# Statistics of x ahead of the weights, weight splits on ScalarE and GpSimd, and fewer taps in the first and last row

**Profiler page.** One profiled execution on the slowest core, in us unless ns is written; L12 is line 12 of the kernel. 1 busy time (PEld: TensorE's weight loads), 2 busy tenths in 40 slices (PEclk: granted clock), 3 DMA queues, 4 the chain that ended last, 5 costly groups with the idle time before them and its releaser, 6 DMA issues.

```text
span 4300.5 us, 114704 instructions
## 1 busy us (share of the span) xinstructions
PE 3960.3 (92%) x43854; PEld 3308.8 (77%) x43854; DVE 3925.5 (91%) x7376; ACT 3173.7 (74%) x5123; POOL 3523.1 (82%) x2566
## 2 busy tenths in 40 slices
PE   0289999999999999999999999999999999999996
PEld 0168888888888888888888888888888888888885
DVE  8889999999999999999999999999999999999991
ACT  0067778778777877877777787777778778777874
POOL 0168888888888888888888888888888888888885
PEclk9989999999999999999999999999999999999998
DMA  9301111111111111111111111111111111111101
GB/s 390 135 20 41 44 31 46 38 31 46 38 43 34 46 38 31 46 38 41 36 46 38 31 46 38 36 40 42 42 31 46 38 31 46 39 44 32 46 24 34
DMA packets 114795, 213.24 MB, mean 50 GB/s; under 512 B 19664, under 2 KB 86096, under 8 KB 111184
## 3 DMA queue, kind: packets, MB, share of 16 engines
q1 hardware_dynamic: 114256, 205.90, 15.3%
HBM read 155.50 MB, written 50.33 MB: 48 GB/s over the span
## 4 chain that ended last, share of the span: by engine, by line
PE 57%; POOL 23%; issue 14%; DVE 4%; DMA 1%; ACT 0%; POOLq 0%; SPq 0%; DVEq 0%; ACTq 0%
PE shared L1114 16%; PE shared L1158 14%; PE conv L1114 10%; POOL xt L383 4%; POOL L L424 4%; PE shared L1210 4%; POOL yboth L470 3%; PE ybank L1254 3%; PE ybank L1234 3%; POOL CE L415 3%; POOL Xboth L435 3%; POOL ylo L477 3%; PE shared L1200 2%; POOL R L401 2%; DVE yboth L783 2%
## 5 line engine op out<-in xcount | busy, mean ns | idle before, releaser
L401 POOL TENSOR_TENSOR R<-dAs,cst 128x1024 fp32r<-128x1024 f32 x384 | 782.2, 2037 | 267.9 <-PE shared L1210 228.0
L835 DVE SCALAR_TENSOR_TENSOR acc<-conv,wcv,acc 128x504 f32<-128x504 f32 x1152 | 823.4, 729 | 25.4 <-ACT acc L602 21.7
L839 DVE SCALAR_TENSOR_TENSOR acc<-conv,wcv,acc 128x504 f32<-128x504 f32 x1152 | 824.5, 734 | 11.4
L477 POOL TENSOR_TENSOR ylo<-yboth,yhi 128x768 fp32r<-128x768 f32 x256 | 474.4, 1853 | 160.1 <-ACT yhi L552 160.1
L470 POOL TENSOR_TENSOR yboth<-ya,yboth 128x512 f32<-128x512 f32 x384 | 494.8, 1289 | 52.6 <-ACT ya L543 48.2
L424 POOL TENSOR_TENSOR L<-L,G 128x512 f32<-128x512 f32 x384 | 492.4, 1289 | 16.3 <-ACT L L656 16.3
L1114 PE MATMUL conv<-xhi,win_lo 128*128 128x512 f32 (+1 forms) x1344 | 413.8, 416 | 57.5 <-DVE xlo L992 28.9
L552 ACT ACTIVATE yhi<-yboth 128x768 fp32r<-128x768 f32 x256 | 215.9, 844 | 306.3 <-PE shared L1158 289.1
L962 DVE TENSOR_TENSOR yboth<-ybank,Xboth 64x512 f32<-64x512 f32 (+1 forms) x576 | 396.0, 688 | 49.6 <-PE ybank L1254 37.7
L543 ACT ACTIVATE ya<-shared,bet,gam 128x512 f32<-128x512 f32 x384 | 300.2, 782 | 134.1 <-POOL yboth L470 85.6
L1114 PE MATMUL conv<-xlo,win_hi 128*128 128x512 f32 (+1 forms) x1344 | 389.2, 398 | 0.0
(11 more groups left out here) (131 smaller groups left out, 10241.2 us busy)
## 6 DMA issues: line engine op xcount, KB each, us to landing
xt<-in_x_channels_dram SPq DMA_DIRECT2D x64, 768.0 KB, 4.4
xres<-in_x_dram SPq DMA_DIRECT2D x512, 96.0 KB, 2.6
out_dram<-xres SPq DMA_DIRECT2D x512, 96.0 KB, 3.0
yboth<-in_x_channels_dram SPq DMA_DIRECT2D x8, 2048.0 KB, 9.8
acc<-in_x_channels_dram SPq DMA_DIRECT2D x8, 2048.0 KB, 9.8
Xboth<-in_x_channels_dram SPq DMA_DIRECT2D x8, 2048.0 KB, 9.8
yboth<-in_L_conv_W_in_dram SPq DMA_DIRECT2D x2, 790.0 KB, 9.0
Xboth<-in_W_out_dram SPq DMA_DIRECT2D x1, 1152.0 KB, 8.7
```

Of the source, the lines that this page charges most:

```text
L401: pool.tensor_tensor(R[:, :, :, :].rearrange("p s h l -> p (s h) l"), a, tri.unsqueeze(1).to_broadcast([128, 16, W]), ALU.mult).then_inc(s ...
L477: pool.tensor_tensor(ylo[:, p % 2], yz[:, :, 128 * p:128 * p + 128], yhi[:, p % 2].bitcast(F32), ALU.subtract).then_inc(sem["ylo"], 1)
L835: return dve.scalar_tensor_tensor(out=a[:, :, 1:W], in0=s3[:, :, 0:W - 1], scalar=weight(ky, 0), in1=a[:, :, 1:W], op0=ALU.mult, op1=ALU.add)
L839: return dve.scalar_tensor_tensor(out=a[:, :, 0:W - 1], in0=s3[:, :, 1:W], scalar=weight(ky, 2), in1=a[:, :, 0:W - 1], op0=ALU.mult, op1=A ...
```

**Old kernel.**

| what | value |
|---|---|
| time, median of 3 runs | 4304.25 us (4301.71 to 4314.41) |
| the profiled execution: time, span | 4302.28 us, 4300.5 us |
| mean granted TensorE clock | 0.991 |
| TensorE matmul busy | 3960.3 us, 92% |
| VectorE busy | 3925.5 us, 91% |
| GpSimd busy | 3523.1 us, 82% |
| ScalarE busy | 3173.7 us, 74% |
| chain that ended last, by engine | PE 57%, POOL 23%, issue 14%, DVE 4%, DMA 1% |

**Reference program.**

```python
def layer(x):                                   # x: (8, 64, 64, 384)
    v = group_norm(x, groups=32)                # mean and variance over H, W and 12 channels, per image
    zxbcdt = v.reshape(8, 4096, 384) @ W_in     # 384 -> 768 (z) + 768 + 32 (xBC) + 12 (dt)
    z, xBC, dt = split(zxbcdt)
    dt = softplus(dt + dt_bias)
    xBC = silu(conv3x3_depthwise(xBC, W_conv, padding="SAME") + b_conv)
    xi, Bm, Cm = split(xBC)                     # 12 heads of 64; 16 states each
    y = ssd_scan(xi * dt, -exp(A_log) * dt, Bm, Cm, chunk=64) + xi * D_param
    y = layer_norm(y) * gamma + beta
    return x + (y * silu(z)) @ W_out            # 768 -> 384
```

**Change tried.** x is streamed ahead of most of the weights; W_in comes between the blocks of x, W_out behind the last. ScalarE writes the high parts of the weights and GpSimd the low parts. The last block of x comes in four transfers of two image rows, each with statistics of its own. The first row's norm is 24 `tensor_scalar` operations on VectorE instead of two operations on GpSimd. In the first row the three taps that would go to the row above it, and the setting of constant accumulators for them, go; in the last row the two taps (and ScalarE's `begin_row`) that would start the row below it go.

```diff
@@ tiles and loads
-        wst = [spare[k % 2][:, 0:W_in.shape[1]] for k in range(KC)]
-        wost = Xboth[:, 0:MT * C].rearrange("p (m n) -> p m n", n=C)
+        wst = [v[:, 0:2 * DI] for v in (xt[:, :, :].rearrange("p k n -> p (k n)"), spare[1], xt[:, :, :].rearrange("p k n -> p (k n)"))]
+        wtail = ya[:, 0:KC * (W_in.shape[1] - 2 * DI)].rearrange("p (k n) -> p k n", k=KC)
+        wost = yboth[:, 0:MT * C].rearrange("p (m n) -> p m n", n=C)
@@ sync
-            for k in range(2):
-                sp.dma_start(wst[k], W_in[128 * k:128 * k + 128, :]).then_inc(s_wst[k], 16)
-            sp.dma_start(wost, W_out.rearrange("(m p) n -> p m n", p=128)).then_inc(s_wout, 16)
...
+                parts = TAIL if n == NBLOCK - 1 else 1
+                rows = BROWS // parts
+                for i in range(parts):
+                    at = BROWS * blk + rows * i
+                    sp.dma_start(stage[n % 3][:, rows * i * TOK:rows * (i + 1) * TOK],
+                                 xch[128 * k:128 * k + 128, at:at + rows].rearrange("p h n -> p (h n)")).then_inc(
+                                     s_chunk[n % 3] if parts == 1 else s_part[i], 16)
+
+            for n in range(NBLOCK):
                 if n == 2:
-                    sp.wait_ge(s_wsplit, 8)
-                    sp.dma_start(wst[2], W_in[256:384, :]).then_inc(s_wst[2], 16)
-                    sp.wait_ge(s_wosplit, 2)
-                if n == 3:
+                    for k in range(2):
+                        sp.dma_start(wst[k], W_in[128 * k:128 * k + 128, 0:2 * DI]).then_inc(s_wst[k], 16)
+                    sp.dma_start(wtail, W_in[:, 2 * DI:].rearrange("(k p) n -> p k n", p=128)).then_inc(s_wtail, 16)
+                if n == 6:
+                    sp.wait_ge(s_wsplit, 1)
+                    sp.dma_start(wst[2], W_in[256:384, 0:2 * DI]).then_inc(s_wst[2], 16)
+                if n == 5:
...
-                    sp.wait_ge(s_wsplit, 16)
+                if n == 12:
+                    sp.wait_ge(s_wsplit, KC + 3)
                     sp.dma_start(gmat, groups.rearrange("p (k j c) -> p k j c", k=KC, j=KC)).then_inc(s_grp, 16)
                 load_block(n)
+            sp.wait_ge(s_stat, B * (NBLOCK - 2))
+            sp.dma_start(wost, W_out.rearrange("(m p) n -> p m n", p=128)).then_inc(s_wout, 16)
@@ gpsimd
             pool.memset(mhalf24, -0.5).then_inc(s_pow, 1)
+            for k in range(KC):
+                pool.wait_ge(s_whi, k + 1)
+                pool.tensor_tensor(win_lo[:, k, 0:2 * DI], wst[k], win_hi[:, k, 0:2 * DI].bitcast(F32), ALU.subtract).then_inc(s_wsplit, 1)
...
             pool.tensor_tensor(rstd24, var24, mhalf24, ALU.pow).then_inc(s_pow, 1)
+            pool.wait_ge(s_wosplit, 1)
+            pool.tensor_tensor(wout_lo[:, :, :], wost, wout_hi[:, :, :].bitcast(F32), ALU.subtract).then_inc(s_wosplit, 1)
...
             def scale_row(n):
-                if not n.exists():
+                if not n.exists() or n.first():
@@ scalar
+            for k in range(KC):
+                act.wait_ge(s_wst[k], 16)
+                act.activation(win_hi[:, k, 0:2 * DI], wst[k], ACT.Copy).then_inc(s_whi, 1)
...
+            act.wait_ge(s_wout, 16)
+            act.activation(wout_hi[:, :, :], wost, ACT.Copy).then_inc(s_wosplit, 1)
...
             def begin_row(t, tile):
-                if not t.exists():
+                if not t.exists() or t.last():
@@ vector
-            for k in range(KC):
-                if k == 2:
-                    dve.wait_ge(s_wout, 16)
-                    dve.tensor_copy(wout_hi[:, :, :], wost).then_inc(s_wosplit, 1)
...
-            dve.wait_ge(s_wsplit, 8 * KC)
...
+                for i in range(parts):
+                    if parts == 1:
+                        dve.wait_ge(s_chunk[n % 3], 16 * (n // 3) + 16)
+                    else:
+                        dve.wait_ge(s_part[i], 16)
+                    v = stage[n % 3][:, rows * i * TOK:rows * (i + 1) * TOK].rearrange("p (h b w) -> p b h w", h=rows, b=B)
+                    for b in range(B):
+                        dve.bn_stats(bnst[:, k, b, blk + i], v[:, b]).then_inc(s_stat, 1)
...
+            dve.wait_ge(s_gn, 2)
+            dve.wait_ge(s_xin, 16)
+            for k in range(KC):
+                for b in range(B):
+                    v = xt[:, k, W * b:W * b + W]
+                    last = dve.tensor_scalar(v, v, gn_s[:, k, b:b + 1], gn_t[:, k, b:b + 1], ALU.mult, ALU.add)
+            last.then_inc(sem["xn"], 2)
-            dve.memset(acc[:, 1], 0.0).then_inc(s_init, 1)
-            dve.memset(acc_bc[:, 1], 0.0).then_inc(s_init, 1)
-            dve.wait_ge(s_init, 8)
-            for m in range(MT):
-                ins = dve.tensor_scalar(acc[:, 0, m], acc[:, 1, m], bcv[:, m:m + 1], None, ALU.add)
...
+                if t.first() and k < 6:
+                    if k == 1:
+                        wait(dve, "cv_mm", t, o + 1)
+                        dve.tensor_scalar(this, src, weight(1, 1), bias, ALU.mult, ALU.add).then_inc(sem["tap"], 2)
+                    elif k == 3:
+                        wait(dve, "tap", t, 6 * o + 2)
+                        left(a3, 1).then_inc(sem["tap"], 2)
+                    elif k == 5:
+                        wait(dve, "tap", t, 6 * o + 4)
+                        right(a3, 1).then_inc(sem["tap"], 2)
+                    return
+                if t.last() and k >= 6:
+                    return
@@ tensor
-            pe.wait_ge(s_wsplit, 24)
+            pe.wait_ge(s_wsplit, KC + 3)
...
-                wait(pe, "tapb", t, 2 * (o - 1))
+                if t.last() and o >= 2:
+                    wait(pe, "tap", t, 6 * (o - 1))
+                else:
+                    wait(pe, "tapb", t, 2 * (o - 1))
```

More of the change, by code:

```diff
@@ L207, in build @@
         sameimg = cst[:, SAMEIMG:SAMEIMG + 32]
+        TAIL = 4
         sem = {name: semaphore(name) for name in PER_ROW}
@@ L214, in build @@
         s_wst = [semaphore(f"s_wst{k}") for k in range(KC)]
+        s_whi = semaphore("s_whi")
+        s_wtail = semaphore("s_wtail")
+        s_part = [semaphore(f"s_part{i}") for i in range(TAIL)]
         s_wsplit = semaphore("s_wsplit")
@@ L268, in build @@
         spare = [yboth[:, BROWS * TOK:], accs[:, BROWS * TOK:]]
-        wst = [spare[k % 2][:, 0:W_in.shape[1]] for k in range(KC)]
-        wost = Xboth[:, 0:MT * C].rearrange("p (m n) -> p m n", n=C)
-        bnst = spare[0][:, 0:KC * B * NBLK * 6].rearrange("p (k b n s) -> p k b n s", k=KC, b=B, n=NBLK)
+        wst = [v[:, 0:2 * DI] for v in (xt[:, :, :].rearrange("p k n -> p (k n)"), spare[1], xt[:, :, :].rearrange("p k n -> p (k n)"))]
+        wtail = ya[:, 0:KC * (W_in.shape[1] - 2 * DI)].rearrange("p (k n) -> p k n", k=KC)
+        wost = yboth[:, 0:MT * C].rearrange("p (m n) -> p m n", n=C)
+        tails = [(0, NS, 2 * DI + B0), (NS, 2 * NS, 2 * DI + C0), (2 * NS, 2 * NS + NH, 2 * DI + DT0)]
+        NBLOCK = KC * NBLK
+        bnst = spare[0][:, 0:KC * B * (NBLK + TAIL - 1) * 6].rearrange("p (k b n s) -> p k b n s", k=KC, b=B, n=NBLK + TAIL - 1)
         gmat = spare[1][:, 0:KC * KC * 128].rearrange("p (k j c) -> p k j c", k=KC, j=KC)
@@ L301, in load_block @@
                     sp.wait_ge(s_stat, B * (n - 2))
-                sp.dma_start(stage[n % 3], xch[128 * k:128 * k + 128, BROWS * blk:BROWS * blk + BROWS].rearrange("p h n -> p (h n)")
-                             ).then_inc(s_chunk[n % 3], 16)
-            for n in range(KC * NBLK):
-                if n == 2:
-                    sp.wait_ge(s_wsplit, 8)
-                    sp.dma_start(wst[2], W_in[256:384, :]).then_inc(s_wst[2], 16)
-                    sp.wait_ge(s_wosplit, 2)
-                if n == 3:
+                parts = TAIL if n == NBLOCK - 1 else 1
[6 more added lines that the diff above has]
+            for n in range(NBLOCK):
+                if n == 2:
+                    for k in range(2):
[5 more added lines that the diff above has]
+                if n == 5:
                     sp.dma_start(wcv[:, :, :], W_conv[0:DI, :].rearrange("(m p) k -> p m k", p=128)).then_inc(s_small, 16)
@@ L366, in _ @@
             pool.memset(mhalf24, -0.5).then_inc(s_pow, 1)
+            for k in range(KC):
+                pool.wait_ge(s_whi, k + 1)
+                pool.tensor_tensor(win_lo[:, k, 0:2 * DI], wst[k], win_hi[:, k, 0:2 * DI].bitcast(F32), ALU.subtract).then_inc(s_wsplit, 1)
+            for n, (a, b, at) in enumerate(tails):
+                pool.wait_ge(s_whi, KC + n + 1)
+                pool.tensor_tensor(win_lo[:, :, at:at + b - a], wtail[:, :, a:b], win_hi[:, :, at:at + b - a].bitcast(F32),
+                                   ALU.subtract).then_inc(s_wsplit, 1)
             pool.wait_ge(s_pow, 1)
@@ L522, in _ @@
         def _(act):
+            act.wait_ge(s_init, 4)
+            for k in range(KC):
+                act.wait_ge(s_wst[k], 16)
+                act.activation(win_hi[:, k, 0:2 * DI], wst[k], ACT.Copy).then_inc(s_whi, 1)
+            act.wait_ge(s_wtail, 16)
```

(34 more changed lines are left out.)

**Predicted.** Before the first row a single chain runs, its new statistics stretch bound by transfers; the first row's taps are nearly all VectorE. Gains 12 + 3 + 10 + 2 = 27 us give 4277 us, range 4266 to 4290.

**After the run.** Change in run time: -0.25%.

| what | value |
|---|---|
| time after, median of 14 runs | 4293.57 us (4291.63 to 4298.4) |
| time before beside it, median of 14 runs | 4303.99 us |
| ratio after to before | 0.9975, 95% interval 0.9967 to 0.9983 |
| the profiled execution's span | 4291.2 us, mean granted TensorE clock 0.991 |
| VectorE busy | 3900.4 us (25.1 less) |

What follows compares the result with a forecast made beforehand.

Steps and rivals of the forecast that it cites:

- another side: Rival: weight and x transfers or GpSimd's subtractions hold VectorE back; statistics gain 3 us, TensorE-bound first row 5; 4296 us, chance 0.10.
- The statistics: Before the first row: transfers bound the stretch, 53.6 MB at 415 GB/s, so aggregates end near 136 instead of 148, 12 us less.
- a short tail: End of the statistics: only a short tail after the transfers, because the last block of x comes in quarters.
- From the statistics to the first xlo: Aggregates' end to first xlo, 17.7 us: constant accumulators go, 24 small norm operations on VectorE cost 3 us; some 3 us less.
- a danger beside the statistics: In the rival: GpSimd's subtractions beside the statistics might hold VectorE back, so that the statistics gain only 3 us.
- The first row: First to second xlo, 51 us: 21 VectorE taps of 0.73 us go, 15 us; with waits for TensorE and ScalarE, 10 counted.
- The last row: End of the kernel: 14 taps go, but VectorE is not the limit there; 2 us less.
- The start carries through to the end: All rows between first and last: unchanged, with PE's steady chain simply starting earlier.

**Why the prediction was wrong.**

The direction held and the size did not: 27 us were forecast and 10.4 measured. The main cause of what was measured is the edge part: the taps that the first row no longer does, which make that row 9.1 us shorter. With the edge part alone, put on the kernel before, the kernel took 4292.85 us, the whole change took 4293.57. The rest of the forecast was to come from the preparation, and there two steps failed, the statistics and the way from them to the first row, by 7.3 and 6.4 us. The forecast also named another side, 4296 us with a chance of 0.10. That came nearer to the time, but only in part by its mechanism: it had the statistics gain 3 us (4.7 were measured), and the first row, bound by TensorE, gain 5 (9.1).

**The statistics, forecast 12 us earlier, were 4.7.** The step that failed was to take the stretch for bound by transfers up to its end, and to count bytes: "about 53.6 MB at 415 GB/s are 129 us", and a short tail. The profile before had already said that VectorE did the 24 blocks and three aggregates in 122.1 us with hardly a gap. VectorE (4.84 us a block) and the transfers (5.05 by rate) are about equal here, and no delay was made up: the stretch took the first block's arrival, plus 122.1, plus the waits. The first block came at 8.7 us; then VectorE waited 10.7 us between blocks 2 and 20 (of 0 to 23), nearly all ahead of block 7; and the quarters added 2.1: 8.7 + 122.1 + 10.7 + 2.1 = 143.6, and 143.3 were measured (the 122.1 hold 0.8 us of waits of their own). The waits have names: without the transfer of W_in the aggregates ended at 137.3 us; with eleven small transfers moved from ahead of block 5 to the end, and the last block whole, they ended at 137.7. W_in was in the forecast, as bytes: its 2.4 MB at 415 GB/s are nearly the 6 us that it cost. The small transfers and the price of the quarters were not; the sum put them at nothing, and they cost 5.6 us. With these two gone the end, 137.7, was 1.7 us from the forecast 136, so that end alone does not tell a count of bytes from VectorE's work plus its waits. What speaks against transfers as the limit up to the end is that VectorE waited only 0.6 us for x behind block 7 and not at all for the last block. In the kernel before, the small transfers held nobody: they came while VectorE had blocks in hand, and it worked from 25.9 to 49.6 us without a wait.

**The quarters of the last block, forecast as a short tail, were a cost.** VectorE had no wait there, with quarters or with one transfer, so there was no arrival to hide: 32 small statistics took 6.27 us instead of 4.84, and aggregates over more pieces 2.63 instead of 1.98.

**From the statistics to the first xlo, forecast 3 us shorter, it was 3.4 longer.** The xlo here is the low part of the first normalised row, for which TensorE waits. The forecast let some 8 us of setting accumulators go and put 3 us of norm on VectorE in their place. Three terms failed. The accumulators ran beside GpSimd's norm, so that without them, with the edge part alone, the stretch was only 1.0 us shorter (16.7 instead of 17.7). The 24 small operations of the norm, estimated at 3 us, took 5.44; GpSimd's two operations took 5.6 before (2.76 each and their gap). So moving the norm to VectorE gives next to nothing. And GpSimd's new subtraction for W_out starts at the moment when the copy into gn_s can start; the copy took 5.00 us instead of 0.18. With that subtraction put behind the first xlo, the copy took 0.18 us again, the stretch 16.3 us instead of 21.1, and the kernel 4289.29 us. I had named GpSimd's subtractions as a danger beside the statistics; there they did no harm (4.85 us a block beside the subtraction for W_in, `win_lo`), and the harm came where I did not look, in one tiny operation on the path. The Trainium skill, page SBUF — State Buffer, section Who interferes with whom, says that a VectorE copy can take the port pair that GpSimd uses, and that the later of the two then blocks fully until the first is done. The trace agrees: the copy ended 0.04 us after the subtraction (157.12 and 157.08).

**The first row, forecast 10 us shorter, was 9.1** (51.2 to 42.1 us between the first two xlo; 41.8 with the edge part alone). The mechanism held: 21 operations of VectorE less, and somewhat more waiting. That the size came so near is partly luck: the forecast took 15 us of work away and gave 5 back for waiting, but VectorE's busy time fell by only 11.0 us, and its idle time rose by only 1.9 (8.8 before, 10.7 after).

**The last row, forecast 2 us, gives nothing that is clear.** From the last xlo to the end it is 187.1 us before (4113.4 to 4300.5) and 186.4 after (4104.8 to 4291.2). In the profiles of the five other kernels with the same last row it is 186.1 to 187.7 us. The last row was not tried alone.

**The start carries through to the end, roughly.** What the second xlo gains (10.4 us) is still 9.3 in the profiled span. In the profiled executions of the five variants the span's gain lies between 4.9 us less and 0.5 more than that of their second xlo. So the step held in the main; what is lost on the way was not followed up.

With both losses mended (the subtraction later, the last block whole and the small transfers at the end) the ratio to the kernel before was 0.9947 (0.9930 to 0.9963) instead of 0.9975 (0.9967 to 0.9983); the forecast's, 4277 / 4304.25 = 0.9937, lies inside that interval. That is another kernel, and does not make the forecast of this change right.

**What to carry to other kernels.**

When two resources run at the same rate through a stretch, add the arrival of the first piece, the whole work of the consumer, and every later hole; an average rate hides them. Give small transfers a price of their own, since their bytes show none. Before cutting a last transfer into parts, look whether its reader waits for it at all. When work moves to an idle engine, look for the shortest operation on the critical path that falls beside it, not only for the longest.

**What the runs showed of the hardware that I had not expected.**

- A VectorE copy of 128x24 took 5.00 us beside a GpSimd subtraction of 5.03 us and 0.18 us without it. The statistics operation was not slowed by such a subtraction: 4.85 us a block beside `win_lo`, 4.84 alone.
- The same seems to show in a small `tensor_scalar` (128x48) of the first row: it took 0.60 us in the kernel before and 1.76 us in the changed one, and in both it ended 0.05 us after GpSimd's shift of the next row (177.34 and 177.29 us; 175.98 and 175.93 us). In the traces of all seven kernels it ends 0.03 to 0.05 us after that shift; no run moved the shift away.
- Eleven transfers of 0.1 to 27 KB each, ahead of a 2 MB block, made VectorE wait 3.68 us for it; moved away, 0.77.
- A `tensor_scalar` on 128x64 took 227 ns in a row of 24 (5.44 us); one on 128x512, eight times the size, takes about 800 ns.
